# The drain of a fused attention and expert kernel, written out as its own sequence

## The diff under test

- `HANDOVER` becomes 8 in place of 10: eight shared tiles come ahead of the lists, in S banks 0 to 3 with no reuse, and tiles 8 to 15 get their shared product in `unrouted`.
- TensorE's loop ends at step 15. The rest is written out: `transpose_u`, `rank`, `route` and `shared` are called in a fixed order, with the shared products between the steps of the chain of the last tiles.
- The transposed `u` of tiles 14 and 15 goes to the last bank of `S` (`u_bank`), the ranks of 13, 14 and 15 to `T` (`rank_bank`), where `A` and `O` were used.
- The count is the sum of two matmuls, with `seen` (up to tile 14) and with `chosen` of tile 15, and comes right behind the ranks of 15; it no longer waits for `pos_ready`. VectorE leaves out the last update of `seen`.
- The softmax's two subtractions, `shifted` and `second`, move from behind the shared additions to step 17 of VectorE's loop, where the first shared addition was; all four shared additions follow the table.
- GpSimd multiplies the mean by `rstd2` and by -1 in one instruction with a scalar read from memory, in place of two instructions.

```diff
-HANDOVER = 10
+HANDOVER = 8
+DRAIN = TILES - 3
...
+        def u_bank(t):
+
+            return S[:, BANKS - 1, 0:D].rearrange("p (c n) -> p c n", c=DC) if t > DRAIN else A2
+
+        def rank_bank(t):
+
+            return T[:, 0, 0:EXPERTS] if t >= DRAIN else O[:, 0:EXPERTS]
...
-                    nc.gpsimd.tensor_tensor(shift2[:, one], mv2[:, t, 0:1], rstd2[:, one], ALU.mult).then_inc(shift2_ready, 1)
-                    pool.wait_ge(shift2_ready, t + 1)
-                    nc.gpsimd.tensor_scalar(shift2[:, one], shift2[:, one], -1.0, None, ALU.mult).then_inc(norm2_ready, 1)
+                    nc.gpsimd.tensor_scalar(shift2[:, one], mv2[:, t, 0:1], rstd2[:, one], -1.0, ALU.mult, ALU.mult).then_inc(norm2_ready, 1)
...
-                    V.tensor_tensor(seen[:, :], seen[:, :], chosen[:, :], ALU.add)
+                    if t < TILES - 1:
+                        V.tensor_tensor(seen[:, :], seen[:, :], chosen[:, :], ALU.add)
...
                 if s == TILES + 1:
-                    take_shared(0)
+                    V.tensor_tensor(shifted[:, :, :], logits[:, :, :], top8[:, :, 0:1].to_broadcast([P, TILES, EXPERTS]),
+                                    ALU.subtract).then_inc(shifted_ready, 1)
+                    V.tensor_tensor(second[:, :], top8[:, :, 1], top8[:, :, 0], ALU.subtract).then_inc(shifted_ready, 1)
...
-            for i in range(1, 5):
+            for i in range(HANDOVER // 2):
                 take_shared(i)
 
-            V.tensor_tensor(shifted[:, :, :], logits[:, :, :], top8[:, :, 0:1].to_broadcast([P, TILES, EXPERTS]),
-                            ALU.subtract).then_inc(shifted_ready, 1)
-            V.tensor_tensor(second[:, :], top8[:, :, 1], top8[:, :, 0], ALU.subtract).then_inc(shifted_ready, 1)
...
-            for s in range(TILES + 3):
+            for s in range(TILES):
...
-            pe.wait_ge(pos_ready, TILES)
-            M(B[:, 0:EXPERTS], ones16[:, :], seen[:, :], start=True, stop=True).then_inc(count_psum, 1)
-
-            for t in range(3, HANDOVER):
-                shared(t)
+            def transpose_u(t):
+
+                pe.wait_ge(u_ready, t + 1)
+                for c in range(DC):
+                    last = transpose(u_bank(t)[:, c, :], urow[t % NR][0][:, c * P:(c + 1) * P])
+                last.then_inc(uT_psum, 1)
+
+            def rank(t):
+
+                pe.wait_ge(chosen_ready, t + 1)
+                if t > DRAIN:
+                    pe.wait_ge(rank_taken, t)
+                M(rank_bank(t), ones16[0:1, :], region16[0:1, :], start=True, stop=False)
+                M(rank_bank(t), before16[:, :], chosen[:, :], start=False, stop=False)
+                M(rank_bank(t), ones16[:, :], seen[:, :], start=False, stop=True).then_inc(rank_psum, 1)
+
+            def route(t):
+
+                pe.wait_ge(uT_ready, t + 1)
+                if t == TILES - 1:
+                    pe.wait_ge(r_taken, t)
+                for c in range(DC):
+                    last = M(O[:, 0:EXPERTS], uT[t][:, c, :], cent[:, c, :], start=(c == 0), stop=(c == DC - 1))
+                last.then_inc(r_psum, 1)
+
+            t = TILES - 1
+            pe.wait_ge(s_ready, 3 * TILES)
+            transpose_u(t - 1)
+            pe.wait_ge(p_ready, 3 * TILES)
+            rank(t - 2)
+            pe.wait_ge(o_ready, TILES)
+            for c in range(DC):
+                last = transpose(A[:, c, :], o_sb[t % 2][:, c * P:(c + 1) * P])
+            last.then_inc(oT_psum, 1)
+            pe.wait_ge(wsr_ready, 1)
+            pe.wait_ge(uT_ready, t - 1)
+            shared(0, (0,))
+            pe.wait_ge(oT_ready, t + 1)
+            pe.wait_ge(out_taken, t)
+            for c in range(DC):
+                last = M(B[:, 0:D], oT[:, c, :], wo[:, c, :], start=(c == 0), stop=(c == DC - 1))
+            last.then_inc(out_psum, 1)
+            route(t - 1)
+            shared(0, (1,))
+            shared(1)
+            shared(2)
+            rank(t - 1)
+            transpose_u(t)
+            shared(3)
+            route(t)
+            shared(4)
+            rank(t)
+            pe.wait_ge(out_taken, TILES)
+            M(B[:, 0:EXPERTS], ones16[:, :], seen[:, :], start=True, stop=False)
+            M(B[:, 0:EXPERTS], ones16[:, :], chosen[:, :], start=False, stop=True).then_inc(count_psum, 1)
+            shared(5)
+            pe.wait_ge(uT_ready, TILES)
+            for n in range(6, HANDOVER):
+                shared(n)
...
-                    pe.wait_ge(ws_taken, 4 + 2 * k)
+                    pe.wait_ge(ws_taken, min(4 + 2 * k, HANDOVER))
```

More of the change, by code:

```diff
@@ L401, in _ @@
                     act.wait_ge(uT_psum, t + 1)
-                    nc.scalar.activation(uT[t][:, :, :], A2, ACT.Copy).then_inc(uT_ready, 1)
+                    nc.scalar.activation(uT[t][:, :, :], u_bank(t), ACT.Copy).then_inc(uT_ready, 1)
                 if is_tile(s):
@@ L637, in _ @@
                     V.tensor_tensor(placed[:, :, :], onehot[:, :, :],
-                                    O[:, 0:EXPERTS].unsqueeze(1).to_broadcast([P, TOPK, EXPERTS]),
+                                    rank_bank(t).unsqueeze(1).to_broadcast([P, TOPK, EXPERTS]),
                                     ALU.mult).then_inc(rank_taken, 1)
-                    V.tensor_tensor(seen[:, :], seen[:, :], chosen[:, :], ALU.add)
+                    if t < TILES - 1:
+                        V.tensor_tensor(seen[:, :], seen[:, :], chosen[:, :], ALU.add)
                     dve.wait_ge(rank_taken, t + 1)
@@ L805, in values, with shared @@
                 last.then_inc(o_psum, 1)
-            def shared(t):
-                if t >= 2 * BANKS:
-                    pe.wait_ge(ws_taken, t - t % 2 - 2 * BANKS + 2)
-                pe.wait_ge(uT_ready, t + 1)
-                for c in range(DC):
-                    last = M(S[:, t // 2 % BANKS, t % 2 * D:(t % 2 + 1) * D], uT[t][:, c, :], wsr[:, c, :], start=(c == 0), stop=(c == DC - 1))
-                last.then_inc(ws_psum, 1)
+            def shared(t, halves=range(DC)):
+                for c in halves:
+                    last = M(S[:, t // 2, t % 2 * D:(t % 2 + 1) * D], uT[t][:, c, :], wsr[:, c, :], start=(c == 0), stop=(c == DC - 1))
+                if c == DC - 1:
+                    last.then_inc(ws_psum, 1)
             pe.wait_ge(arrived["const"], 16)
@@ L905, in _ @@
                     values(s)
-                if s == TILES:
-                    pe.wait_ge(wsr_ready, 1)
-                    pe.wait_ge(s_ready, 3 * TILES)
-                    shared(0)
-                    shared(1)
-                if s == TILES + 1:
-                    shared(2)
-            pe.wait_ge(pos_ready, TILES)
-            M(B[:, 0:EXPERTS], ones16[:, :], seen[:, :], start=True, stop=True).then_inc(count_psum, 1)
-            for t in range(3, HANDOVER):
-                shared(t)
+            def transpose_u(t):
[3 more added lines that the diff above has]
+                last.then_inc(uT_psum, 1)
```

## What the kernel has to compute

```
x = x + attention(layernorm(x), ctx, ctx, lens)      # 16 heads of 16, 77 keys, masked softmax, Wq Wk Wv Wo
u = layernorm(x)
s = softmax(u @ centroids.T + expert_biases)         # 16 experts
g = the two largest entries of s, in their places    # top 2
routed = sum over experts of g * (u @ Wr[e].T + br[e])
shared = (sum of u @ Ws[n].T over 2 + sum of bs) / 2
x = x + u + routed + shared
```

## The kernel as it stood

| | us |
|---|---|
| median of three runs | 273.76 (271.21 to 274.52) |
| the profiled execution | 273.51 |
| its span in the profile | 271.5 |
| TensorE busy | 223.9 (82%) |
| VectorE busy | 152.5 (56%) |
| GpSimd busy | 118.4 (44%) |
| ScalarE busy | 94.1 (35%) |

### Profiler output for the unedited kernel

The page is one execution under the profiler, slowest core; times in us unless marked ns, Lnnn a source line. Parts: engine busy times, 40 slices in busy tenths (PEclk is TensorE's granted clock), DMA queues, the critical chain, the costliest instruction groups (busy, mean ns, idle before and its releaser), DMA issues.

```text
span 271.5 us, 5156 instructions
## 1 busy us (share of the span) xinstructions
PE 223.9 (82%) x1561; PEld 190.4 (70%) x1561; DVE 152.5 (56%) x481; ACT 94.1 (35%) x221; POOL 118.4 (44%) x208
## 2 busy tenths in 40 slices
PE   0597999999899999999977979788699499688692
PEld 0586788888688888778876758676478387566481
DVE  1658879677666688766684363655534033140451
ACT  3233454555455456455444210321223122120021
POOL 5310434272445543445544370167475566665000
PEclk9999999999999999999999576999599869999598
DMA  5999999999999999995100123576543644200996
GB/s 175 364 439 426 397 291 351 410 407 375 397 393 383 383 392 391 396 393 213 41 19 26 41 92 103 156 210 194 151 144 118 168 131 130 83 0 1 338 353 238
DMA packets 25322, 65.93 MB, mean 243 GB/s; under 512 B 4171, under 2 KB 20685, under 8 KB 22864
## 3 DMA queue, kind: packets, MB, share of 16 engines
q1 hardware_dynamic: 16768, 52.64, 53.6%
q0 software_dynamic: 3840, 8.42, 9.3%
q10 hardware_dynamic: 4688, 4.54, 5.0%
HBM read 21.26 MB, written 46.42 MB: 249 GB/s over the span
## 4 chain that ended last, share of the span: by engine, by line
PE 68%; issue 7%; DVE 7%; DMA 7%; ACT 5%; another core or an unknown queue 2%; ACTq 2%; POOL 1%; POOLq 0%; DVEq 0%
PE O L803 13%; PE B L762 7%; PE A L729 6%; PE B L876 5%; PE S L729 5%; PE S L813 5%; PE S L774 4%; PE B L943 4%; DMA wr<-y 4%; PE T L729 4%; PE T L943 4%; PE O L943 3%; PE A L943 3%; ACT xnT L364 2%
## 5 line engine op out<-in xcount | busy, mean ns | idle before, releaser
L498 POOL DMA_INDIRECT y<-yrow,lrow x48 | 47.5, 990 | 37.8 <-DVE yrow L707 22.2
L492 POOL DMA_INDIRECT lists<-urow,pos x32 | 32.9, 1028 | 16.3 <-issue 15.7
L349 ACT ACTIVATE pT<-T 128x512 f32<-128x512 f32 (+1 forms) x48 | 25.2, 525 | 35.3 <-PE T L729 33.7
L426 ACT ACTIVATE uTl<-S 128x256 f32<-128x256 f32 x48 | 17.2, 383 | 51.7 <-PE S L729 31.1
L597 DVE TENSOR_REDUCE rowmax<-S 128x16 f32<-128x1232 f32 x16 | 23.1, 1441 | 15.5 <-PE S L774 15.4
L803 PE MATMUL O<-vfront,pT 128*128 128x34 f32 x256 | 30.2, 273 | 1.4 <-DVE logits L655 1.4
L803 PEld LDWEIGHTS O<-vfront,pT 128*128 128x128 f32 x256 | 29.9, 192 | 1.6 <-DVE logits L655 1.6
L729 PE MATMUL T<-const,s_sb 128*128 128x128 f32 (+1 forms) x160 | 25.4, 272 | 0.8 <-ACT pT L349 0.8
L607 DVE TENSOR_TENSOR s_sb<-S,rowmax 128x512 f32<-128x512 f32 (+1 forms) x48 | 25.0, 575 | 0.0
L762 PE MATMUL B<-xnT,wq 128*128 128x128 f32 x128 | 19.2, 296 | 5.0 <-ACT xnT L364 5.0
L762 PEld LDWEIGHTS B<-xnT,wq 128*128 128x128 f32 x128 | 16.5, 202 | 6.9 <-issue 6.1
(11 more groups left out here) (168 smaller groups left out, 404.0 us busy)
## 6 DMA issues: line engine op xcount, KB each, us to landing
lists<-lrow SPq DMA_DIRECT2D x16, 2056.0 KB, 38.9
lrow<-lists SPq DMA_DIRECT2D x48, 128.5 KB
wr<-in_wrT SPq DMA_DIRECT2D x1, 4096.0 KB, 15.6
br<-in_br SPq DMA_DIRECT2D x1, 2048.0 KB, 20.5
wr<-y SPq DMA_DIRECT2D x8, 256.0 KB, 7.1
wr<-y ACTq DMA_DIRECT2D x8, 256.0 KB, 7.6
x<-in_x SPq DMA_DIRECT2D x2, 512.0 KB, 8.0
out<-x SPq DMA_DIRECT2D x8, 128.0 KB, 6.4
```

The costliest lines, as they stand in the source:

```text
L349: nc.scalar.activation(pT[t % 2][0:rows, c0:c1, :], T[0:rows, 0:c1 - c0, :], ACT.Exp).then_inc(p_ready, 1)
L492: nc.gpsimd.indirect_dma_start(out=lists, out_offset=bass.IndirectOffsetOnAxis(ap=pos[:, t, c:c + 1], axis=0), in_=urow[t % NR][c][:, :], ...
L498: nc.gpsimd.indirect_dma_start(out=y_dram, out_offset=bass.IndirectOffsetOnAxis(ap=lrow[:, k % NL, D:ROW].bitcast(i32), axis=0), in_=yrow[ ...
```

## Timing with the edit

New time over old: 0.989, so faster.

| | before | after |
|---|---|---|
| median (range), us | 274.14 (271.21 to 274.81) | 269.57 (268.52 to 271.13) |
| the profiled execution | 273.51 | 269.59 |
| its span | 271.5 | 267.8 |

The ratio is 0.989 with a 95% interval of 0.984 to 0.993: about 1.1% less, within the 2% that count as the same here. The forecast was 270.1.

The account below looks back on a forecast made before the run. The prediction took the list stage and all behind it as a 96.6 us block hanging on y(0), set by the drain. L = 151.1 + 12.5 = 163.6, effective y(0) 171.5 against 174.90: gain 3.4, forecast 270.1, range 266.6 to 273.2.

Parts of the forecast that it names:

- likeliest case: Clock holds in the drain, lists start at half clock: 270.1 us, on its own 268.8 to 271.4, chance 0.45.
- The bound: List stage and all behind it form a block of 96.6 us hanging on y(0), which the drain sets.
- y(0): Start of the first routed scatter into `y`; 174.90 before, forecast at an effective 171.5.
- Free banks and the clock: Drain: projection starts at 150.1 instead of 150.72; gain 1.5 us if the clock holds, 0.6 if it falls.
- E: End of tile 15's output projection in the drain; forecast 151.1, or 152.0 if the clock falls.
- the clock falls in the drain again: Rival: shared products at half rate delay tile 15's routing; L = 166.1, gain 0.9, 272.6 us, chance 0.22.
- L: SyncE's load of the first list, after the drain's scatters and table; forecast at 163.6.
- The fused instruction: GpSimd's layernorm: gains 0.28 us in the drain; off the path in the loop, TensorE reading that row four microseconds later.
- Scatters and table: From E to L: 12.5 us by the six list scatters, 11.7 by the table, so scatters set L.
- Lists start cold: TensorE idles over 5 us before the lists, so half clock: y(0) = L + 7.2, second list 2.1 behind.
- The last stretch: End of kernel: eight more shared matmuls for tiles 8 and 9, 1.7 us, hidden in TensorE's 3.90 wait for `y`.
- The breaks: Waits between list-stage scatters into `y`, 12.2 us, left unexplained; rival that they shrink: 267.0 us, chance 0.15.

Follow-up runs that it names:

- e1: The kernel before with GpSimd's fused multiply alone; 273.90 us, ratio 0.9935 to the kernel before.
- e5: The kernel before with HANDOVER = 8 alone, all other orders as they were; 272.35 us, ratio 0.997 to the kernel before.
- e4: The kernel after with 12 throwaway matmuls on TensorE ahead of the first list; 272.06 us, ratio 0.993 to the kernel before.
- e12: The kernel after with a small GpSimd operation (128x4) ahead of every list-stage scatter but the first; 295.37 us, ratio 1.080 to the kernel before.
- e2: The kernel after with GpSimd's two instructions of before put back; 275.30 us, ratio 0.9934 to the kernel before.
- e6: The kernel after with tile 13's two list scatters ahead of tile 15's layernorm in step 16; 269.82 us, ratio 0.988 to the kernel before.
- e8: The kernel after with list-stage rows sent by plain DMA from ScalarE's queue, not to their places; 247.25 us, ratio 0.908 to the kernel before.

## Review

### Why the forecast came out

269.57 lies inside the 268.8 to 271.4 that the prediction gave its likeliest case, and "the same within 2%" is the outcome that it gave 0.74. The chain behind it was right, but the close hit is partly luck: a gain in the loop that was left out, a list stage that gave back more than allowed, and a clock that stayed up where it mostly falls. By the two half-changes the parts differ as well: the prediction had 0.28 for the fused instruction and 3.1 for the rest, the times have about 1.8 and 1.8.

*The bound.* One block behind y(0), whose start the drain sets, was right; the block lost 1.2 us (96.6 to 97.8): the stage took 1.4 more, the end 0.3 less.

*Free banks and the clock.* The size was right in the profiled execution: 1.55 of 1.5 from the division to E, with the clock kept. The reason, that the filled gaps keep it, isn't shown. In the three executions with the old drain (before, e1, e5) it fell around the projection, but with the new one it fell ahead of E in nine of eleven. The rival "the clock falls in the drain again" (0.22) had L at 166.1 and the time at 272.6; e4 and e12, with L at 165.5 to 165.6, are this case, though most of their delay came in the loop's last steps, which no case of the prediction covers. Where the clock fell, the piece to E still gained 0.3 to 1.1, about the 0.6 that it gave for this.

*The fused instruction.* In the drain right (0.27 for the instruction, 0.26 gained). "In the loop the instruction is off the path" is the step that failed. The row that TensorE reads four microseconds later was indeed off the path; the two scatters behind the instruction in GpSimd's program were not, because they hold back the completion that ScalarE's copy out of bank `A` waits for, and TensorE waits for that copy, 0.24 less in a step of the kernel after. It was worth 1.8 us in e1 and, with all its uncertainty, some 1.3 between the ratios of after and e2, which weren't run side by side. In the profiled execution 1.2 of it didn't show, for a later start, which is one reason why the sum fits so well with a term missing.

*Scatters and table.* 12.2 for 12.5. The term from the last scatter to L was 2.69 and not 3.01. In the kernel before the two ways were nearly level: SyncE had the fourth register at 164.91 and its last wait for a scatter ended at 165.16. In the kernel after the scatters bind, as taken; e6 puts the table 0.8 behind.

*Lists start cold.* Right: idle 5.50 (over 5), product 0 at 1.91, y(0) = L + 7.43 for 7.2 (the prediction's own terms, 6.1, 0.25 and 0.95, add up to 7.3). The second scatter came 1.49 later, not 2.1: its product took 1.28, because the clock came back at 169.4. So the 0.8 set aside for it was 0.2, and the rest of what the list stage gave back were breaks.

*The last stretch.* Hidden, as the prediction said; e5 has it, with two shared tiles fewer in front and nothing else, and is no slower than before.

*The breaks.* The prediction left 12.2 us "not explained by the rows". This is where it was blind: they are the largest loss in the stage beside GpSimd's own pace, and they vary between profiled executions (10.8 to 15.3) by more than the change's single parts are worth.

### What to carry to other kernels

An engine's small instruction may matter for what is queued behind it, not for its own reader: before calling one "off the path", follow the DMAs behind it and ask what they disturb. Where an idle engine starts work late although its input is done, compare the delay with the last start of an indirect DMA on GpSimd, and look which of several late completions the next engine really waits for. Where the clock of the profiled execution matters to a reading, look at it in more than one execution. If a stage issues such transfers back to back, look whether its feeding engines wake together in bursts; a plain DMA, where addresses allow one, removed both the pace and the holding here.

### What the runs showed of the hardware

- After GpSimd started an indirect scatter, TensorE's completions reached VectorE and ScalarE only about 1.45 us later: 1.41 to 1.51 over the loop's steps in before and after, whether the matmul ended 0.60 or 0.33 before. With scatters 3 us away the wait was 0.07. The held completions then came one behind the other, in the loop 0.05 apart (111.13, 111.18, 111.23 in before). Completions of VectorE and ScalarE weren't held.
- With scatters 1.29 apart, some completions got through at once and others were held for 5 us (183.68 to 188.71, by when GpSimd had stopped). Why some pass I did not find out.
- An operation of GpSimd's own between two scatters added 0.48 to 0.49 to the issue of the next (0.78 and 0.79 for 0.30), at both sizes tried (0.24 and 0.60). In both kernels the scatter also waits for a semaphore of that operation; the two weren't told apart.
- Without scatters the lists ran at 1.08 each, with the DMA engines at 0.80 and 238 GB/s (200 to 220 in e8).
